# Low-bit compare on 16-bit integers, and the wide one-hots reading a 16-bit row of integers

**Trace summary.** The page is one execution under the profiler, slowest core; times in us unless marked ns, Lnnn a source line. Parts: engine busy times, 40 slices in busy tenths (PEclk is TensorE's granted clock), DMA queues, the critical chain, the costliest instruction groups (busy, mean ns, idle before and its releaser), DMA issues. The chain is left out here.

```text
span 2448.4 us, 39241 instructions
## 1 busy us (share of the span) xinstructions
PE 2225.6 (91%) x13968; PEld 1840.3 (75%) x13968; DVE 1618.3 (66%) x3601; ACT 1222.4 (50%) x2932; POOL 769.9 (31%) x848
## 2 busy tenths in 40 slices
PE   5999999889999998888889998999899898997699
PEld 4999999844545446887788998888898898984444
DVE  4999999800000003999689898998889898983100
ACT  4999999800000003887356555555555555553300
POOL 3000000000000000000377777777777777750000
PEclk7999999989999998999799888989899989987799
DMA  3455455688695972763344545555454545440585
GB/s 104 108 149 168 124 148 162 169 302 284 229 318 190 357 262 46 137 120 69 115 140 144 164 146 160 156 150 165 139 166 141 166 139 166 138 137 28 198 301 183
DMA packets 450138, 409.29 MB, mean 167 GB/s; under 512 B 198650, under 2 KB 346980, under 8 KB 449930
## 3 DMA queue, kind: packets, MB, share of 16 engines
q1 hardware_dynamic: 406116, 298.75, 40.6%
q0 software_dynamic: 38656, 106.27, 14.5%
q10 hardware_dynamic: 5158, 1.61, 0.3%
HBM read 275.48 MB, written 110.58 MB: 158 GB/s over the span
## 5 line engine op out<-in xcount | busy, mean ns | idle before, releaser
L1630 POOL DMA_INDIRECT l_kv_rows<-rows_kv,src_i x784 | 742.1, 947 | 266.2 <-issue 227.3
L1815 PE MATMUL psum<-w_onehot,w_lo_weighted 128*128 128x225 f32 (+4 forms) x1960 | 364.2, 335 | 8.8 <-DVE w_onehot L1714 8.7
L1815 PEld LDWEIGHTS psum<-w_onehot,w_lo_weighted 128*128 128x128 f32 x1960 | 341.8, 204 | 26.8 <-DVE w_onehot L1714 12.0
L1083 PE MATMUL psum<-l_dense_in,l_h_rows 128*128 128x512 f32 (+1 forms) x870 | 349.5, 548 | 0.0
L741 PE MATMUL psum<-w_onehot,w_lo_weighted 128*128 128x225 f32 (+4 forms) x1960 | 340.3, 320 | 4.5 <-DVE w_onehot L714 4.5
L1714 DVE TENSOR_SCALAR w_onehot<-psum,blk_key 128x225 f32<-128x225 f32 (+4 forms) x980 | 337.1, 385 | 0.0
L741 PEld LDWEIGHTS psum<-w_onehot,w_lo_weighted 128*128 128x128 f32 x1960 | 320.0, 191 | 8.0 <-DVE w_onehot L714 4.6
L1658 ACT ACTIVATE w_lo_weighted<-w_lo,blk_w 128x128 f32<-128x128 bf16 x980 | 307.5, 392 | 0.0
L1127 DVE TENSOR_TENSOR l_layer_out<-psum,dinv_bcast 128x512 f32<-128x512 f32 (+1 forms) x21 | 13.1, 624 | 429.8 <-PE psum L1083 414.6
L761 ACT ACTIVATE w_lo_weighted<-w_lo,blk_w 128x128 f32<-128x128 bf16 x882 | 273.5, 402 | 17.7 <-DVE w_lo L707 17.4
L1083 PEld LDWEIGHTS psum<-l_dense_in,l_h_rows 128*128 128x128 f32 x870 | 151.0, 191 | 146.4 <-issue 146.4
(11 more groups left out here) (281 smaller groups left out, 2918.0 us busy)
## 6 DMA issues: line engine op xcount, KB each, us to landing
l_dense_in<-dense_w SPq DMA_DIRECT2D x105, 1280.0 KB, 6.0
dense_w<-w_columns SPq DMA_DIRECT2D x25, 1600.0 KB
dense_w<-w_columns SPq DMA_DIRECT2D x12, 3200.0 KB, 12.7
counts<-w_count_columns SPq DMA_DIRECT2D x25, 800.0 KB
l_dense_in_early<-dense_w SPq DMA_DIRECT2D x15, 1280.0 KB, 6.5
l_kv_rows<-rows_kv,src_i POOLq DMA_INDIRECT x784
l_q_window<-rows_q SPq DMA_DIRECT2D x196, 32.0 KB
rows_kv<-w_columns SPq DMA_DIRECT2D x5, 640.0 KB, 3.3
```

The source lines that it names most:

```text
L1083: last = nc.tensor.matmul(ps[i % 4][:, 0:w], HR[:, l % 2, h, :], slot(u)[:, h % HS, 0:w], start=(h == 0), stop=(h == NB - 1 and not own), ...
L1630: pool.indirect_dma_start(out=KV[:, k, t, :], out_offset=None, in_=t_kv, in_offset=bass.IndirectOffsetOnAxis(ap=srcI[:, g, t:t + 1], axis= ...
L1815: last = nc.tensor.matmul(B_PS[j % 2][:, a:a + n], BLW[:, j % SL, t, :], BOH[:, j % SL, o:o + n], start=(t == 0), stop=(t == TB - 1), skip ...
```

**Starting point.**

| | before |
|---|---|
| profiled execution | 2450.11 us |
| its span | 2448.4 us |
| PE / DVE / ACT / POOL busy | 2225.6 / 1618.3 / 1222.4 / 769.9 us |
| first build, PE's L741 matmuls | 340.3 us, x1960 |
| first build, DVE's wide one-hots (L714) | 232.3 us, x980 |
| first build, DVE's low-bit compare (L707) | 160.1 us, x196 |
| layer 2, DVE's low-bit compare (L1708) | 159.3 us, x196 |
| layer 2, POOL's gathers (L1630) | 742.1 us, x784, from 1206.1 to 2187.3 us |

**Task.**

```python
x = x + _L0_gnn_ref(h, edge_index, edge_weight, ...)    # three convolutions: out[dst] += w * h[src]
x = x + _L1_gnn_ref(h, edge_index_t, ...)               # attention over unweighted edges
x = x + _L2_gnn_ref(h, edge_weight1, edge_index, ...)   # per-edge scores of 8 heads
x = x + _L3_gnn_ref(h, src, dst, dt=edge_weight, norm=edge_weight_n2, decay_lam)
```

**Modification.** The low source bits `LO` are held in fp16 and a 16-bit copy `iota16b` of the row of integers is made once. Both low-bit compares read these two, from SBUF in both stages (in layer 2 the integers came from PSUM). The wide one-hots of the first build read the 16-bit row and still write fp32; those of layer 2 stay as they were. VectorE's share of `LW` is no longer made by compare and multiply, but from `LB` by one multiply, behind a wait for `LB`.

```diff
-        LO = sb("blk_src_lo", [P, TB, NBK])
+        LO = sb("blk_src_lo", [P, TB, NBK], FP16)
+        iota16b = sb("iota400_16", [P, 400], FP16)
+        iota128 = iota16b[:, 0:P]
...
+                    V.tensor_copy(iota16b[:], iota400[:]).then_inc(wx, 1)
...
-                            V.tensor_tensor(LB[:, k, :, :], iota400[:, None, 0:P].to_broadcast(shape),
+                            V.tensor_tensor(LB[:, k, :, :], iota128[:, None, :].to_broadcast(shape),
                                             LO[:, :, j:j + 1].to_broadcast(shape), ALU.is_equal).then_inc(s_lb, 1)
                             if j % 2:
-                                V.tensor_scalar(LW[:, k, TB - 1, :], iota400[:, 0:P], LO[:, TB - 1, j:j + 1], weights[:, TB - 1, j:j + 1],
-                                                ALU.is_equal, ALU.mult)
+                                dve.wait_ge(s_lb, j + 1)
+                                V.tensor_scalar(LW[:, k, TB - 1, :], LB[:, k, TB - 1, :], weights[:, TB - 1, j:j + 1], None, ALU.mult)
                             for t, o, a, n in cols(j):
-                                last = V.tensor_scalar(OH[:, k, o:o + n], iota400[:, a:a + n], KEY[:, t, j:j + 1], None, ALU.is_equal)
+                                last = V.tensor_scalar(OH[:, k, o:o + n], iota16b[:, a:a + n], KEY[:, t, j:j + 1], None, ALU.is_equal)
...
-                            V.tensor_tensor(BLB[:, j % SL, :, :], IOTA[:, None, 0:P].to_broadcast(shape),
+                            V.tensor_tensor(BLB[:, j % SL, :, :], iota128[:, None, :].to_broadcast(shape),
                                             LO[:, :, j:j + 1].to_broadcast(shape), ALU.is_equal).then_inc(b_lb, 1)
```

**Effect.** Run time went up by 2.1%.

The changed kernel takes 2502.84 us (median of 8 runs, 2497.18 to 2509.36) against 2451.35 us for the kernel before on the same chips (8 runs): a ratio of 1.0214, 95% interval 1.0192 to 1.0236. It is 51.5 us slower. The profiled execution took 2513.32 us (its span is 2511.6 us), some 10 us above the median.

What follows compares the result with a forecast made beforehand. DVE was taken to pace the first build, with PE and ACT close behind, and GpSimd layer 2's loop. The first build's +3 to +5 us, with nothing for layer 2, gave 2451 us, range 2440 to 2466 us.

Steps and rivals of the forecast that it cites:

- layer 2's term: Layer 2's loop: GpSimd paces it at 1.25 us a gather, 980 us in all; VectorE's time is off the path, nothing added.
- strongest way to a slower end: Layer 2's compare, both inputs from SBUF, holds GpSimd's index reads 0.25 us each, 196 times: 49 us more, 2497 us.
- the 0.20 for slower: Whole kernel: the chance of 0.20 given to an end slower by over 0.5%.
- The compare keeps its rate in 16 bits: First build's low-bit compare: repeated low bits keep 0.92 ns an element; a doubled rate would give 2442 us.
- The wide one-hots, which read a 16-bit row and write fp32, gain nothing: First build's wide one-hots: expected unchanged at 328 ns for 225 columns and 256 ns for 75, still writing fp32.
- The first build, 3 to 5 us slower: Fifth tile of 98 odd blocks 0.05 us shorter, new wait 0.10 us: net 5 us more, +3 to +5 after slack.

**Why the prediction was wrong.**

The prediction was 2451 us, within 2440 to 2466 us, with no change as the likeliest case; the kernel takes 2502.84 us.

**The main cause.** Layer 2's low-bit compare used to read its row of integers from PSUM and now reads both inputs from SBUF. A gather that GpSimd begins to issue while such a compare runs, and that still has it running about 0.13 us later, ends only some 0.82 us after the compare (126 of 129 such gathers were held). 130 of 784 gathers are lengthened, by up to 0.98 us, 48.6 us in all. GpSimd paces that loop, so it takes 1027.6 instead of 981.2 us. With the PSUM operand put back in that one line of the changed kernel the whole took 2460.9 us. With the SBUF operand alone put into the kernel before, still fp32, it took 2496.95 us beside 2453.01 us. With the SBUF operand in every second compare of the kernel before it took 2472.17 us.

**The step that failed: layer 2's term was set to zero.** The prediction said that GpSimd paces layer 2 at 1.25 us a gather, 980 us in all, so that VectorE's time there is off the path; its sum of +3 to +5 us held the first build alone and nothing for layer 2, where the loop then took 46.4 us more. The pace was right, and VectorE's time did not matter: its compares take 814 ns after 813. What does not follow from it is that VectorE's operands do not matter. The engine that paces a loop can be slowed by one that has slack: the operand's place alone, with the compare at the same 0.81 to 0.82 us, lengthened GpSimd's loop by 44.8 us. The prediction named this as its strongest way to a slower end, at 0.25 us for each of 196 compares, 49 us and 2497 us, but gave it only a part of the 0.20 for slower. That its 49 us meet the 48.6 us of the trace is in part luck: no reading of the profile stood behind the 0.25 us, and what the trace has is 130 held gathers that lose 0.37 us each. The 16 bits drew the attention; the operand's place was the larger edit.

The Trainium skill (SBUF — State Buffer, Who interferes with whom) says that a VectorE instruction with two SBUF inputs contends with a GpSimd instruction that reads SBUF, since its second input comes through a read interface that both share. By that rule the trace agrees: the gathers take their indices from SBUF, and where every second compare read SBUF, the compare from PSUM (one SBUF input) lengthened none of the 88 gathers that met it and the one from SBUF 55 of 61. The same section of the Trainium skill infers that a `tensor_tensor`, which took no time from a DMA in an earlier probe, takes only the read side of the shared ports while descriptor generation needs the write side; that would leave the gathers alone. The measurement decides: these gathers were held. That it is their read of the indices that waits was not isolated; the traces show the hold, and its timing by the starts and ends.

**The compare keeps its rate in 16 bits: right.** 818 ns after 817 in the first build. The low bits repeat one value along the row; that this repetition is the reason was not isolated, as no run had a 16-bit compare without it. The time agrees with the sentence of the Trainium skill that the prediction drew on (Vector Engine (DVE) Microarchitecture Reference, 5.1): with one element read again and again, a two-source op with 2-byte operands ran at one element a cycle.

**The wide one-hots, which read a 16-bit row and write fp32, gain nothing: right.** 330 ns after 328 at 225 columns, 256 after 256 at 75.

**The first build, 3 to 5 us slower: right.** It lost 4.6 us (418.0 after 413.4 us), and 4.5 us with layer 2's compare put back alone; the two runs that left the build as it was had 412.7 and 413.2 us. The prediction foresaw 0.05 us less for the fifth tile of each odd block and 0.10 us more for a new wait in front of it. The tile fell from 349 to 295 ns on the mean, 0.05 us less (the prediction took 330 ns, from one instance). In one odd block the timeline shows it starting 0.85 us after the compare's start where it had started 0.74 us after it, 0.11 us for the new wait against the 0.10 us foreseen; the next one-hot follows 0.20 us later where it had been 0.25 us. Net 0.06 us for each of 98 odd blocks is 5.9 us, slightly more than the 4.6 us seen. Over all odd blocks the new wait costs 0.12 us on the mean. That the wait causes the loss was argued from these lines; no run took the wait out alone.

**What to carry to other kernels.**

Before moving an operand of VectorE between PSUM and SBUF, ask which loop it runs in and whether GpSimd paces that loop: here a compare of 0.81 us with two SBUF inputs held gathers that met it until its end, though VectorE itself had time to spare. A copy of a constant kept in PSUM may look odd and still pay; here it was worth some 44 us. And 16 bits alone need not buy speed: here one kind of instruction had an input that repeats a single value and the other wrote fp32, and neither became faster.

**What the runs showed of the hardware that was not expected.**

- The hold has sharp edges. A gather of the changed kernel was held if the compare had begun before it and was still running 0.13 us after its start (126 of 129), and hardly when the compare began within those 0.13 us (1 of 4). With the fp32 row from SBUF it was 128 of 130 and again 1 of 4; with every second compare from SBUF 53 of 53, and 1 of 8, by 0.07 us. A gather that starts late in a compare loses only what is left of it: one begun 0.17 us into a compare took 1.46 us, one begun 0.53 us into it 1.10 us.
- A held gather mostly ends 0.81 to 0.83 us after the compare (120 of 130 in the changed kernel, 117 of 131 with the fp32 row from SBUF, but only 25 of 60 with every second compare from SBUF). All that end 0.84 us or more after it, up to 0.94 us, met a compare that a short `tensor_scalar` follows at once (L1766 in the kernel after, L1762 before). The longest gather, 1.92 us, shows it. It is also the exception to the order of starts, as it began before all three instructions (kernel after, start us, us):

```profile
1322.91 1.92 POOL L1634 DMA_INDIRECT l_kv_rows<-rows_kv,src_i  x1 [0.30 <-issue]
1322.97 0.21 DVE L1763 TENSOR_TENSOR l_scores<-l_scores,edge_attr 128x64 f32<-128x64 f32 x1
1323.10 0.81 DVE L1712 TENSOR_TENSOR w_lo<-iota,blk_src_lo 128x640 bf16<-128x640 f16 x1
1323.84 0.18 DVE L1766 TENSOR_SCALAR l_scores<-l_scores 128x64 f32<-128x64 f32 x1
```

  It ended at 1324.83 us, 0.81 us after the last of the three (1324.02 us).
- Short instructions hold gathers too, but have little to take. L1763 above, L1759 in the kernel before, reads both of its inputs from SBUF and lasts 0.21 us. In the kernel before, 9 gathers began while it ran and still had it running 0.13 us later; 7 of them took 0.97 to 1.03 us. The small `tensor_scalar`, with one SBUF input, did the same to a gather begun right behind its start. Both in the kernel before (start us, us):

```profile
1983.92 0.21 DVE L1759 TENSOR_TENSOR l_scores<-l_scores,edge_attr 128x64 f32<-128x64 f32 x1
1983.93 1.03 POOL L1630 DMA_INDIRECT l_kv_rows<-rows_kv,src_i  x1 [0.31 <-issue]
...
1943.84 0.18 DVE L1762 TENSOR_SCALAR l_scores<-l_scores 128x64 f32<-128x64 f32 x1
1943.85 0.99 POOL L1630 DMA_INDIRECT l_kv_rows<-rows_kv,src_i  x1 [0.30 <-issue]
```

  The first still runs for 0.07 us after the gather's 0.13 us, and the gather is 0.08 us longer than the usual 0.95 us. In the kernel after, 43 gathers have L1763 running 0.13 us after their start, but in none of them had it begun first, and only the one of 1.92 us is long. A short instruction in the loop before, at no visible cost, is no sign that a longer one is free.
- The compare itself loses almost nothing in these meetings: 814 ns on the mean in the changed kernel, 813 ns before. One that began 5 ns after a gather took 850 ns.
